# Value projections moved ahead of the first score maxima, biased on GpSimd, with extra identity products during the loads

**Profile.** The page is one execution under the profiler, slowest core; times in us unless marked ns, Lnnn a source line. Parts: engine busy times, 40 slices in busy tenths (PEclk is TensorE's granted clock), DMA queues, the critical chain, the costliest instruction groups (busy, mean ns, idle before and its releaser), DMA issues.

```text
span 273.2 us, 7572 instructions
## 1 busy us (share of the span) xinstructions
PE 199.9 (73%) x2386; PEld 165.1 (60%) x2387; DVE 188.5 (69%) x676; ACT 136.6 (50%) x356; POOL 172.5 (63%) x253
## 2 busy tenths in 40 slices
PE   1887899998959887989679999979999994000000
PEld 1554588878949776875347888868888893000000
DVE  6879447635886968828869987766787784775222
ACT  1660864496457625540566967658677673000000
POOL 6591481804462477878777777717777777777760
PEclk9999689999999997999899999999999998555555
DMA  5899999990000011111165788748887866333220
GB/s 132 304 405 301 289 292 291 345 350 1 2 0 1 22 48 48 50 38 58 33 193 185 238 247 245 250 132 279 252 265 238 272 192 191 80 84 90 68 67 10
DMA packets 28505, 45.01 MB, mean 165 GB/s; under 512 B 4779, under 2 KB 10047, under 8 KB 28479
## 3 DMA queue, kind: packets, MB, share of 16 engines
q1 hardware_dynamic: 23615, 36.24, 41.1%
q0 software_dynamic: 4096, 8.40, 11.3%
q10 hardware_dynamic: 768, 0.04, 0.2%
HBM read 22.65 MB, written 22.02 MB: 164 GB/s over the span
## 4 chain that ended last, share of the span: by engine, by line
PE 36%; POOL 24%; DVE 17%; issue 9%; DMA 6%; ACT 4%; POOLq 0%; SPq 0%; DVEq 0%; ACTq 0%
POOL sorted_rows L561 14%; POOL qs L657 9%; PE psO L1473 8%; PE psB L1646 5%; DVE mx L918 4%; PE psA L1637 3%; PE psM L1668 2%; PE psA L1422 2%; PE psO L1668 2%; PE psA L1409 2%; PE psB L1647 2%; DMA result_rows<-Vb 2%; DVE st L880 2%; PE psM L1494 2%; DMA PT<-in_ctx_dram 2%
## 5 line engine op out<-in xcount | busy, mean ns | idle before, releaser
L561 POOL DMA_INDIRECT sorted_rows<-xn_sb,slots x64 | 65.0, 1015 | 22.4 <-issue 18.6
L1296 DVE COPY PT<-keys_sb 128x128 f32 x224 | 37.8, 240 | 10.5 <-issue 9.4
L1473 PEld LDWEIGHTS psO<-Vb,PT 128*128 128x128 f32 x320 | 40.1, 192 | 2.4 <-DVE a_sb L938 1.1
L1473 PE MATMUL psO<-Vb,PT 128*128 128x128 f32 x320 | 41.0, 276 | 0.4 <-DVE a_sb L938 0.4
L657 POOL DMA_INDIRECT PT<-result_rows,slots x32 | 30.3, 948 | 15.3 <-issue 9.1
L1647 PE MATMUL psB<-PT 128*64 128x64 f32 x512 | 38.3, 227 | 0.0
L1646 PE MATMUL psB<-PT 128*64 128x64 f32 x512 | 37.6, 226 | 0.2 <-DVE PT L1296 0.2
L657 POOL DMA_INDIRECT qs<-result_rows,slots x32 | 30.5, 952 | 9.8 <-issue 9.4
L1646 PEld LDWEIGHTS psB<-PT 128*64 128x64 f32 x512 | 33.1, 137 | 5.6 <-issue 5.3
L1647 PEld LDWEIGHTS psB<-PT 128*64 128x64 f32 x512 | 33.6, 137 | 0.0
L918 DVE TENSOR_REDUCE mx<-psA 128x8 f32<-128x616 f32 x32 | 24.6, 794 | 11.8 <-PE psA L1422 11.8
(11 more groups left out here) (220 smaller groups left out, 459.7 us busy)
## 6 DMA issues: line engine op xcount, KB each, us to landing
sorted_rows<-zero SPq DMA_DIRECT2D x32, 256.0 KB, 4.5
result_rows<-Vb SPq DMA_DIRECT2D x32, 256.0 KB
PT<-sorted_rows SPq DMA_DIRECT2D x16, 256.0 KB
Ks<-sorted_rows SPq DMA_DIRECT2D x16, 256.0 KB
sorted_rows<-xn_sb,slots POOLq DMA_INDIRECT x64, 2.3
out_dram<-xn SPq DMA_DIRECT2D x16, 64.0 KB, 1.7
x_sb<-in_x_dram SPq DMA_DIRECT2D x2, 256.0 KB, 3.9
x_sb<-in_x_dram SPq DMA_DIRECT2D x1, 512.0 KB, 5.7
```

What stands on the lines that cost most here:

```text
L561: g.indirect_dma_start(out=xs[:, :], out_offset=bass.IndirectOffsetOnAxis(ap=slots[:, j:j + 1], axis=0), in_=xn2_sb[:, j // TOPK, :], in_o ...
L1296: ins = v.tensor_copy(ke[k][:, (h * CH + j) * P:(h * CH + j + 1) * P], keys_sb[:, bass.ds(es[j], 1), :].rearrange("p a d -> p (a d)"))
L1473: ins = t_.matmul(psO[:, t * P:(t + 1) * P].rearrange("p (a c) -> p a c", c=PC), PT[0][:, v, t * P:(t + 1) * P], cols, start=(j == 0 and t ...
```

**Starting point.**

- median of 3 runs: 276.03 us (273.86 to 276.5)
- profiled execution, its own time: 274.93 us
- its span in the trace: 273.2 us
- mean granted TensorE clock: 0.896
- TensorE matmul busy: 199.9 us (73%)
- VectorE busy: 188.5 us (69%)
- GpSimd busy: 172.5 us (63%)
- ScalarE busy: 136.6 us (50%)
- chain that ended last: TensorE 36%, GpSimd 24%, VectorE 17%, issue 9%, DMA 6%, ScalarE 4%

**Reference program.**

```python
def reference(x, ctx, tau, delta, Wq, bq, Wk, bk, Wv, bv, Wo, bo, expert_sel, keys, values):
    # x (4, 512, 128), ctx (4, 77, 128), 16 heads of 8, 64 experts, 4 chosen for each token
    xn = layernorm(x)
    qh = (xn @ Wq.T + bq).reshape(B, L, 16, 8)
    kh = (ctx @ Wk.T + bk).reshape(B, S, 16, 8)
    vh = (ctx @ Wv.T + bv).reshape(B, S, 16, 8)
    scores = einsum('blhe,bshe->bhls', qh, kh) * tau + delta
    a = softmax(scores / sqrt(8), axis=-1)
    x = x + einsum('bhls,bshd->blhd', a, vh).reshape(B, L, 128) @ Wo.T + bo
    xf = layernorm(x).reshape(-1, 128)
    sel_val, sel_idx = top_k(sigmoid(xf @ expert_sel.T), 4)
    gates = scatter(sel_val at sel_idx)                      # (2048, 64)
    h = einsum('nd,kde->nke', xf, keys)
    return x + einsum('nke,kev->nv', relu(h) * gates, values)
```

**Change tried.** The keys of batches 1 to 3 are projected in one go, into four banks, ahead of the query stack of batch 0. All four value projections go between the first maxima, into `psO`, `psB[0]`, `psM` and `psO` again. ScalarE copies them out without the bias, and GpSimd adds the bias ahead of `spread_values`. The rounding copy of the keys of batches 1 to 3 (`high_keys(1, 1, B)`) and the copy of `selT` go to ScalarE's list ahead of the loop. VectorE takes `low_q(0)` before the other keys and `split_delta`, and `delta_rows(1, 1, B)` and `low_keys(1, 1, B)` after the first maxima. ScalarE does the first norm before the small copy of delta. At its start TensorE multiplies the identity by itself sixteen times.

```diff
--- before.py
+++ after.py
@@ -237,6 +237,8 @@
 
 
         mTp = psM[:, 0:256].bitcast(BF16)
+        other_keys = [psB[0][:, 0:(B - 1) * S], psB[1][:, 0:(B - 1) * S], psO[:, 0:(B - 1) * S], psM[:, 0:(B - 1) * S]]
+        value_place = [psO, psB[0], psM, psO]
         first_keys = [psA[:, g, 0:S] for g in range(NG - 1)] + [psO[:, 0:S]]
         ops = psO[:].rearrange("p (a c) -> p a c", c=PC)
         cnts = [psA[:, 0], psA[:, 0], psA[:, 0], psA[:, 3]]
@@ -261,7 +263,6 @@
         vm_set = sem("vm_set")
         vmask_set = sem("vmask_set")
         pint_set = sem("pint_set")
-        pflt_set = sem("pflt_set")
         hmask_set = sem("hmask_set")
         rm_set = sem("rm_set")
         iota_set = sem("iota_set")
@@ -285,6 +286,7 @@
         delta_set = sem("delta_set")
         v_ps = sem("v_ps")
         vt_sb = sem("vt_sb")
+        vt_biased = sem("vt_biased")
         vb_set = sem("vb_set")
         den_set = sem("den_set")
         xb_ready = sem("xb_ready")
@@ -573,6 +575,10 @@
                 pool.wait_ge(vt_sb, b + 1)
                 if b >= 2:
                     pool.wait_ge(o_ps, 2 * (b - 1))
+                pool.wait_ge(late_in, 16 * 3)
+                g.tensor_tensor(vt[:, b], vt[:, b], bv_bc[:].rearrange("p d -> p () d").broadcast_to([P, 3, D]), ALU.add
+                                ).then_inc(vt_biased, 1)
+                pool.wait_ge(vt_biased, b + 1)
                 vb = Vb[b % 2]
                 for p in range(NG // 2):
                     for a in range(2):
@@ -683,9 +689,9 @@
             def norm2(n):
                 norm(n, x1_sb, xn2_sb[:, n * T:(n + 1) * T], rs2, nm2, nm2_done, xn2_done)
 
+            norm1(0)
             act.wait_ge(delta_in, 16)
             a.copy(dh[3 * HR:P], delta_bc[3 * HR:P]).then_inc(dh_set, 1)
-            norm1(0)
             act.wait_ge(wT_ps, 1)
             a.copy(wT[:, 0], psB[0][:, 0:D]).then_inc(wT_sb, 1)
 
@@ -759,14 +765,25 @@
             copy_q(0)
             copy_stack(0, 0, 0, NG)
             norm1(1)
+
+            def copy_values(b):
+
+                act.wait_ge(v_ps, b + 1)
+                a.copy(vt[:, b], value_place[b][:, 0:3 * D].rearrange("p (c d) -> p c d", c=3)).then_inc(vt_sb, 1)
+
+            copy_values(0)
+            copy_values(1)
+            act.wait_ge(selT_ps, 1)
+            a.copy(selT[:], psB[0][:, 3 * D:3 * D + NE]).then_inc(selT_sb, 1)
+            high_keys(1, 1, B)
+            copy_values(2)
+            copy_values(3)
             for n in range(B):
                 k = n % 2
                 more = n + 1 < B
                 if more:
                     copy_xnT(n + 1)
                 copy_shifts(n, k, 0)
-                if n == 0:
-                    high_keys(1, 1, B)
                 if more:
                     copy_q(n + 1)
                 copy_shifts(n, k, 1)
@@ -866,8 +883,8 @@
             v.tensor_scalar(pint[:, 2:3], pidx[:], 3, None, ALU.bitwise_and).then_inc(pint_set, 1)
             v.tensor_scalar(pint[:, 3:4], pidx[:], 1, 15, ALU.logical_shift_right, ALU.bitwise_and).then_inc(pint_set, 1)
             dve.wait_ge(pint_set, 4)
-            v.tensor_copy(pflt[:, 0:4], pint[:, 0:4]).then_inc(pflt_set, 1)
-            dve.wait_ge(pflt_set, 1)
+            v.tensor_copy(pflt[:, 0:4], pint[:, 0:4]).then_inc(pint_set, 1)
+            dve.wait_ge(pint_set, 5)
             v.tensor_scalar(isd[:], pflt[:, 3:4], float(HG), None, ALU.is_equal).then_inc(isd_set, 1)
             v.memset(isd0[0:3 * HR], 0.0).then_inc(isd0_set, 1)
             v.tensor_scalar(isd0[3 * HR:P], pflt[3 * HR:P, 3:4], float(HG), None, ALU.is_equal).then_inc(isd0_set, 1)
@@ -1132,7 +1149,7 @@
 
             def scaled_keys(i, gi, b0, b1, place):
 
-                dve.wait_ge(kT_ps, NG + (gi // 2 + 1) * 2 if i else gi + 1)
+                dve.wait_ge(kT_ps, NG * i + gi + 1)
                 v.scalar_tensor_tensor(out=KTf[0:3 * HR, gi, b0 * S:b1 * S].rearrange("p (b s) -> p b s", s=S),
                                        in0=place[0:3 * HR].rearrange("p (b s) -> p b s", s=S), scalar=bkS[:, gi:gi + 1],
                                        in1=tau_bc[0:3 * HR, b0:b1].rearrange("p b -> p b ()").broadcast_to([3 * HR, b1 - b0, S]),
@@ -1177,45 +1194,21 @@
                             ALU.max).then_inc(hmask_set, 1)
             low_keys(0, 0, 1)
             norm1_stats(1)
+            low_q(0)
+            for gi in range(NG):
+                scaled_keys(1, gi, 1, B, other_keys[gi])
             split_delta(1, 1, B)
-            low_q(0)
-
-            def values(b):
-
-                dve.wait_ge(v_ps, b + 1)
-                v.tensor_tensor(vt[:, b], (psM if b else psO)[:, 0:3 * D].rearrange("p (c d) -> p c d", c=3),
-                                bv_bc[:].rearrange("p d -> p () d").broadcast_to([P, 3, D]), ALU.add
-                                ).then_inc(vt_sb, 1)
-
-            rest = 3 * S
-
-            def other_keys(gi):
-                scaled_keys(1, gi, 1, B, psB[gi // 2][:, gi % 2 * 256:gi % 2 * 256 + rest])
-
-            for gi in range(2):
-                other_keys(gi)
-            delta_rows(1, 1, B)
             dve.wait_ge(negm_zeroed, 2)
             maxima(0, 0, 0, 2 * T)
             split_max(0, 0)
-            for gi in range(2, NG):
-                other_keys(gi)
-            dve.wait_ge(late_in, 16 * 3)
-            dve.wait_ge(selT_ps, 1)
-            values(0)
+            delta_rows(1, 1, B)
+            low_keys(1, 1, B)
             low_q(1)
-            low_keys(1, 1, B)
-            v.tensor_copy(selT[:], psO[:, 3 * D:3 * D + NE]).then_inc(selT_sb, 1)
             norm1_stats(2)
-            maxima(1, 1, 0, 2)
-            values(1)
-            maxima(1, 1, 2, 4)
-            values(2)
+            maxima(1, 1, 0, 4)
             normalise(0, 0)
             norm1_stats(3)
-            maxima(1, 1, 4, 6)
-            values(3)
-            maxima(1, 1, 6, 2 * T)
+            maxima(1, 1, 4, 2 * T)
             split_max(1, 1)
 
             normalise(0, 1)
@@ -1353,8 +1346,10 @@
             t_ = nc.tensor
 
 
+            pe.wait_ge(ident_set, 1)
+            for t in range(16):
+                t_.matmul(psO[:, 0:P], ident[:], ident[:], start=True, stop=True)
             pe.wait_ge(kc_in, 16 * 2)
-            pe.wait_ge(ident_set, 1)
             t_.transpose(psB[1][:, 0:D], w_nat[:, 1, :], ident[:]).then_inc(wkT_ps, 1)
             for b in range(B):
                 ins = t_.transpose(psM[:, b * S:(b + 1) * S], ctx_nat[:, b, :], ident[0:S, 0:S])
@@ -1367,16 +1362,13 @@
                           wkS[:, gi].rearrange("p r c -> p (r c)"), ctxT[:, b0:b1, 0:S], start=True, stop=True
                           ).then_inc(kT_ps, 1)
 
-            def other_keys(gi):
-                project_k(gi, 1, B, psB[gi // 2][:, gi % 2 * 256:gi % 2 * 256 + 3 * S])
-
             pe.wait_ge(wkS_set, 1)
             pe.wait_ge(ctxT_sb, 1)
             for gi in range(NG):
                 project_k(gi, 0, 1, first_keys[gi])
 
             def project_v(b):
-                place = psM if b else psO
+                place = value_place[b]
                 for c in range(2):
                     t_.matmul(place[:, c * D:(c + 1) * D], ctxT[:, b, c * P:(c + 1) * P], wT[:, 2, :],
                               start=True, stop=True)
@@ -1425,8 +1417,6 @@
 
             def shift_rows(n):
                 pe.wait_ge(split_lo, n + 1)
-                if n == 1:
-                    pe.wait_ge(vt_sb, B)
                 if n >= 2:
                     pe.wait_ge(ex_done, n - 1)
                 for t in range(T):
@@ -1461,8 +1451,7 @@
                     if n:
                         pe.wait_ge(aT_sb, n)
                     else:
-                        pe.wait_ge(vt_sb, 1)
-                        pe.wait_ge(selT_sb, 1)
+                        pe.wait_ge(vt_sb, B)
                         pe.wait_ge(den_set, 4 * NG)
                 if v == UP:
                     pe.wait_ge(att_done, 2 * n + 1)
@@ -1538,8 +1527,9 @@
             ins.then_inc(wT_ps, 1)
             pe.wait_ge(wT_sb, 1)
             project_q(0)
-            for gi in range(2):
-                other_keys(gi)
+            pe.wait_ge(ctxR_sb, 1)
+            for gi in range(NG):
+                project_k(gi, 1, B, other_keys[gi])
             pe.wait_ge(selq_set, 2)
             pe.wait_ge(wT_sb, 2)
             stack_q(0, 0)
@@ -1549,23 +1539,27 @@
                     t_.matmul(place[:, 0:R], qs[0][0:3 * HR, gi, u // 2 * P:(u // 2 + 1) * P], Ks[0][0:3 * HR, gi, 0:R],
                               start=True, stop=True)
 
-            other_keys(2)
+            pe.wait_ge(ctxT_zeroed, 1)
             for u in range(2 * T):
                 scores_for_max(0, 0, u)
                 if u == 0:
-                    other_keys(3)
-                    pe.wait_ge(ctxR_sb, 1)
-                    pe.wait_ge(ctxT_zeroed, 1)
+                    pe.wait_ge(kTf_set, 2 * NG)
+                    project_v(0)
+                elif u == 1:
```

(24 more changed lines are left out.)

**Predicted.** Up to about 50 us, a program-order chain of TensorE, VectorE and ScalarE steps was taken to set the end. Terms of 0.5, 1.0 and 2.0 us made about minus 3.5 us, from 276.0 to 272.4 us, range 269.2 to 275.2.

**Outcome.** The edit saved 1.1% of the run time.

Both kernels were timed in ten executions. The changed kernel took 0.9889 of the time before (95% interval 0.9851 to 0.9927), which on the median before of 275.22 us is 272.2 us. The prediction was 272.4 us. That ratio leaves out five of the ten executions as slow, at 276.3 to 277.4 us with a mean granted TensorE clock of 0.886 to 0.892, against 0.906 to 0.908 in the other five (271.3 to 273.4 us); with them the median of all ten is 274.82 us, hardly under the 275.22 us before.

The account below looks back on a forecast made before the run.

Parts of the forecast that it names:

- The value projections leave the TensorE-bound loop: Loop of batch 0: projections of batches 1 to 3 leave, 0.82 us each, two surely on the chain; minus 1.6 to 2.4 us.
- The rounding copy leaves the chain: Between the shift copies and the next query: the other keys' copy, 0.96 us, is done before; minus 1.0 us.
- The maxima end 0 to 1 us earlier: Batch 0's first maxima start about 1.2 us earlier, but three added value projections on TensorE take most back; middle 0.5 us.
- The identity products are given nothing: At TensorE's start: they run while it waits for loads, so no time was counted for them.
- Part of the half-clock stretch may vanish: TensorE's 0.50 clock from 30 to 34 us may partly go with a fuller maxima stage; up to 2 us.
- these passes as a risk: GpSimd's bias passes, about 1 us each, ahead of second norm and scatter; with later maxima and moved half-clock, 279 us.

**Why the prediction was right.**

The predicted time was 272.4 us in a range of 269.2 to 275.2 us; the changed kernel took 0.9889 of the time before (0.9851 to 0.9927), about 272.2 us. The main cause of the gain is TensorE's, ScalarE's and VectorE's work taken off the chain of waits in the first 50 us. In the two profiled executions 2.0 us came from the value projections that left the loop of batch 0, 1.0 us from the keys' rounding copy that left the gap ahead of the second query, 0.95 us from the earlier low query of batch 0, and 0.9 us from a stretch that ran at full clock; 1.1 us was given back among the first maxima and 0.7 us beside a GpSimd pass. That makes 3.05 of the 3.1 us. The mechanism of the two large terms was right. That the time came out within 0.2 us is in part luck: the forecast took 3.5 us off 276.0 us, the measured step was about 3.1 us off 275.2 us, and a loss of 0.7 us that was in no term met a gain of 0.9 us that was only in the range. And the 3.1 us is that of the executions at a high clock; over all sixteen executions of the changed kernel the mean is 274.1 us, against 275.4 us before.

- **The value projections leave the TensorE-bound loop, taken as 2.0 us.** Right, and shown. From the first maximum of batch 1 to the split of its maxima the chain took 13.99 us before, 11.96 us after, and 14.00 us with the projections alone put back. Two of the three were on the chain, each with its 0.82 us and with a score tile behind it that took 0.43 instead of 0.24 us, which makes the 2.0 us. It is a gross figure: among the first maxima the same projections cost 1.45 us, so their move is worth about 0.6 us net.
- **The rounding copy leaves the chain, 1.0 us.** Right at full clock. From the split of the first maxima to the next low query it took 4.76 us before and 3.76 us after. With the copy alone put back it took 5.19 us: the copy's 0.97 us, and 0.45 us because in the new order VectorE's low keys wait for it and hold back the low query. By the medians that kernel took 276.85 us, 3.7 us over the changed kernel's 273.15 us; in its profiled execution most of what is beyond 1.4 us is half clock, 0.7 us behind the longer gap and 1.3 us behind the expert masks. Where TensorE ran at half clock in this step, the gain was gone: 4.71 us without the identity products and 4.70 us with the value projections back in the loop, though the copy was out of the way in both, since the query projection took its place on the chain.
- **The maxima end 0 to 1 us earlier, in the middle 0.5 us.** This term was mis-sized. The stack did start 0.95 us earlier (15.28 instead of 16.23 us; about 1.2 us was forecast), but the split came at 26.26 instead of 26.11 us: 0.15 us later. TensorE needed 1.72 us for each pair of maxima, where VectorE alone had needed 2 x 0.74 us, and from the low query to the split it took 11.87 instead of 10.77 us. With the three projections out of the stage it took 10.42 us, so they cost 1.45 us there, where the prediction had allowed 0.7 us. The start of the stack hangs on the identity products: 14.92 us without them, and 15.28 to 15.99 us in five traces with them. That the new order in VectorE's and ScalarE's lists made the low query earlier is read from the traces; no run put that order back alone.
- **The identity products are given nothing.** Right for the time of the changed kernel as far as the runs can tell, wrong for what they do. They hold the first weight transpose back from about 6.1 us to between 7.20 and 7.92 us, and they bring the array to full rate for the head: six key products took 0.70 instead of 1.21 us, the query projection 1.10 instead of 2.05 us, although the granted clock is printed as 1.00 in both traces. In the changed kernel the two sides cancel: over all executions the mean is 274.1 us with the products and without them, and at a high clock it took 271.9 us without them (two executions) and 272.1 us with them. Added alone to the kernel before they cost it 0.8% (277.97 us).
- **Part of the half-clock stretch may vanish, worth up to 2 us.** The stretch at 0.50 from about 29 to 35 us was absent in the profiled execution, and eight stack matmuls went from 0.43 to 0.23 us each. Only 0.9 us of it reached the first maximum of the next batch, as ScalarE's copies and the first exponential set the pace there instead (its chain piece at 32.82 us). With the clock at 1.00 from about 31 us on, the step from the second low query to that maximum took 5.22 to 5.25 us in five traces; with half clock in it 6.13 us before and 5.95 us with the rounding copy put back. The stated reason, a fuller stage of maxima, is neither confirmed nor refuted: half clock came back near 28 us when the identity products were left out and the stage stayed full, and also when the projections left the stage and the identity products stayed. Why it stayed away in the changed kernel is open.
- **What the sum lacked: 0.7 us given back.** GpSimd's bias pass of batch 3 fell beside VectorE's expert masks, and the second mask product took 1.10 us instead of 0.42 us, on the chain. With the late bias passes moved forward it took 0.42 us again. The prediction had named these passes as a risk, but for their place in GpSimd's list; the damage was to the neighbour. The Trainium skill, in "SBUF — State Buffer", section "SBUF: two separate sides", says that a GpSimd operation and a VectorE operation with two SBUF inputs hold a shared pair of ports exclusively for a whole instruction. The trace agrees: the pass began inside the first mask product and took 0.96 us more than elsewhere, and the second product (two inputs in SBUF) began inside the pass and grew by 0.68 us. The step's 0.7 us is shown; a gain in the kernel's time from moving the passes is not (273.07 us, and 272.39 us for the changed kernel beside it).
- **What the range did not see: two groups of executions.** Of sixteen executions of the changed kernel nine stood near 272.1 us at a mean granted clock of 0.906 or more and seven near 276.8 us at 0.886 to 0.892; of 52 of the kernel before only seven stood under 0.895. Over all executions the medians are 273.15 and 275.32 us. The low group was never profiled, so where its clock falls is not shown. A hint: in three of the traces of variants with the late bias pass, the clock was also at 0.50 behind the expert masks (between 76 and 82 us), behind a gap that the collision lengthens, and with the passes moved forward only one of twelve executions was low. Twelve and sixteen executions are too few to call that shown. The Trainium skill, in "TensorE: Matmul & The Clock Gate", section "What's actually happening", says that the monitor behind the clock runs freely and does not start anew with the kernel. By that rule one program can meet the half clock at different places from execution to execution, and the spread of mean clocks within each kernel here agrees with it.

**What to carry to other kernels.**

Price moved work at both ends, and by the length of a step rather than by a start time: three projections were worth 2.0 us in the TensorE-bound loop and cost 1.45 us among the maxima, where VectorE had set the pace before, while the start times alone, shifted by a head that scatters by 0.7 us, showed a cost of only 0.8 us. Before giving a pass to an "idle" GpSimd, look at what VectorE does at that very time, since a pass of 1.0 us took 1.97 us and cost VectorE 0.68 us on the chain. And where the granted clock differs between executions, compare at a like clock and also look at how often each kernel meets the low one: here the gain is 3 us at a high clock and 1.3 us in the mean of all executions.

**What the runs showed of the hardware that was not expected.**

- The granted clock is printed as 1.00 from the first instruction on, yet the first matmuls run at about half rate: in the head the same six products took 1.21 us without and 0.70 us behind the identity products. The query projection took 2.05 us there at a printed 1.00, and 2.08 us later in the same execution at a printed 0.50. Durations, not the clock column, tell the state of the array at the start.
- Warm-up products have no fixed price. The sixteen identity products start at 2.03 us in all six traces that have them, but take from 5.33 to 6.05 us, and what waits behind them starts that much earlier or later.
- An array warmed early does not stay warm: in the kernel before with the identity products added, TensorE was busy for 1.54 of the 4 us from 12 to 16 us, and the clock from 16 to 20 us was 0.58 in the mean.
- Gaps that look alike need not end alike. In the 2 us from 72 us and the 2 us from 74 us TensorE was busy for 0.99 and 0.20 us in the repeat of the changed kernel, and the clock stayed at 1.00; without the identity products it was busy for 1.10 and 0.08 us, and the clock fell to 0.50 just before 76 us and stayed there until after 78 us.
